# Order of transfers and layout of the score maxima at the seam between two phases of a cross-attention

## The chip, the cores and the metric

The kernel runs on one core of one Trainium2 chip. The time is device microseconds of one execution. A core has TensorE (PE, with its weight loads PEld), VectorE (DVE), ScalarE (ACT), GpSimd (POOL), the sync engine (SP), which only issues transfers here, and 16 DMA engines that all transfers share.

## The reference

Six sublayers over 512 tokens of 512 features, each `x = x + f(layernorm(x))`. The change lies in the first, a cross-attention of 16 heads of 32 features over 8192 context rows, without biases:

```
q, k, v = (heads(a @ W.T) for a, W in ((x, W_q), (ctx, W_k), (ctx, W_v)))
p = softmax(q @ k.T / sqrt(32))
out = merge(p @ v) @ W_o.T
```

The fourth sublayer is another cross-attention over the same context rows with its own weights; the keys and values of its first 512 rows are computed in the first sublayer's stage.

## The kernel before

The first sublayer has two phases, `context_maxima` and `context_mixing`, in one block: each engine has one instruction stream that runs on from one function into the other, held only by semaphores.

**Phase one** goes over the context in 16 chunks of 512 rows (c = 0 to 15), and then once more (c = 16) for chunk 0 with the second layer's weights. In each chunk POOL splits the transposed context into a high and a low part (L371, L373), TensorE makes keys from three split products (L41), ACT and DVE split the keys in two (L345, L409; with bias for c = 16, L348, L413), and SP stores both parts to HBM (L315). Then come the values (L41, copy L358, store L323). Between half products TensorE scores the queries against the keys for the maxima only (L430), ACT takes the excess of one half of the chunk over the other (L333), and DVE adds and keeps the largest per query, head and chunk in `mxc` (L394). The maxima of head groups 2 and 3 of a chunk are taken during the next chunk's keys, so those of chunk 15 fall into c = 16. Between c = 15 and c = 16 the new weights Wk and Wv are loaded into `ctx_raw` (L319, L321) and split by POOL (L381, L383); TensorE waits for Wk before c = 16. Of the second layer's four value products one is made at the end of phase one, three by phase two's TensorE stream (`Q.second_values`).

**Phase two** runs over 64 units: 4 groups of 4 heads by 16 chunks. SP loads a unit's keys (three DMAs, L534) and values (L538) into one of four buffers; POOL fills rows 96 to 127 of the four key buffers with ones once (L553); TensorE makes 16 scores of 128 keys by 512 queries (L633), ACT takes Exp (L569), DVE adds the probabilities (L601, L604), TensorE multiplies them with the values (L654). The queries' tile `qs` has two more rows, 96 and 97, that meet the ones: high and low part of the negative maximum. They are made at the seam: DVE clears `mx`, sets `ones_at`, and reduces `mxc` over the chunks into 128 columns of which 16 are used, so that after the transposes (L620) head j of group g stands on partition 32 j + g; DVE negates and splits (L587 to L591, semaphore `chained`), and eight DMAs, one for each group and part, write the rows into `qs` (L545).

The order on SP is the order of the code: for c = 15 two key stores, Wk, Wv, the value store; for c = 16 two key stores, then the value store, which waits for all 68 value copies; then phase two, whose `after(sp, done)` asks for the first layer's stores and maxima: load 0, the row DMAs, loads 1 to 3, and the rest as buffers come free. Tiles of phase two lie over tiles of phase one that are done with.

Of the kernel before, what the change touches and what calls it, by code (L numbers as in the profile page):

```python
# [29 lines left out]
def f32(ap):  # L30

    return ap.bitcast(F32)
# [68 lines left out]
def after(eng, done):  # L101

    for sem, count in done:
        eng.wait_ge(sem, count)
# [54 lines left out]
class Queries:  # L159

    def __init__(self, nc, s):
        self.qs = s.sb("qs", [P, HEADS // HPG, HPG, TOK], F32R)
        self.mxc = s.sb("mxc", [P, KT, HEADS, CHUNKS], F32)
        self.keys = nc.dram_tensor("ctx_keys", (2, HEADS // HPG, P, CTX + CHUNK), F32).ap()
        self.values = nc.dram_tensor("ctx_values", (HEADS // HPG, CHUNKS + 1, P, KT * P), F32).ap()
        self.bank = s.stack.enter_context(nc.psum_tensor(f"{s.tag}_bank", [P, 8, 512], F32))

def context_maxima(nc, I, keep, block):  # L170
# [8 lines left out]
    with ExitStack() as stack:  # L179
# [25 lines left out]
        Q.stored = [(stacked, 16 * 3 * HPG), (k_stored[1], 16 * CHUNKS), (v_stored[1], 8 * CHUNKS), (v_full, KT * CHUNKS)]  # L205
        Q.second_stored = [(k_stored[0], 16 * CHUNKS + 32), (v_stored[0], 8 * CHUNKS + 16), (second_lo, 2 * KT)]
        Q.max_read = max_read
# [94 lines left out]
        @block.sync  # L302
        def _(sp):
            after(sp, prepared)
            sp.dma_start(bias_k[:], I["L1_xattn_bk"]).then_inc(bias_in, 16)
            for c in range(CHUNKS + 1):
                if c < CHUNKS:
                    first = CHUNK * (c + 1) % CTX
                    for piece in range(2):
                        sp.wait_ge(cut_lo, KT * c + HALF_TILES * (piece + 1))  # L310
                        sp.dma_start(ctx_raw[:, piece], rows(I["ctxT"])[:, HALF_TILES * piece:HALF_TILES * (piece + 1),
                                                                       first:first + CHUNK]).then_inc(ctx_in[piece], 16)
# [12 lines left out]
        @block.scalar  # L325
        def _(act):
# [8 lines left out]
            for c in range(CHUNKS + 1):  # L335
# [50 lines left out]
        def _(dve):  # L386
# [11 lines left out]
            for c in range(CHUNKS + 1):  # L398
                before, own = maxima_of(c)
                for m in range(KT):  # L400
# [92 lines left out]
def context_mixing(nc, I, keep, block):  # L493
# [5 lines left out]
    done = Q.stored + [(Q.max_read, 2 * PAIRS * CHUNKS)]  # L499
    G = HEADS // HPG  # L500
    with ExitStack() as stack:
# [8 lines left out]
        mx = s.sb("mx", [P, KT, P], F32)  # L510
        neg_max = s.sb("neg_max", [P, TOK], F32)
        nm = s.sb("nm", [P, 2, TOK], F32R)
# [4 lines left out]
        maxed, maxima_full, chained, rows_in = s.sem("maxed"), s.sem("maxima_full"), s.sem("chained"), s.sem("rows_in")  # L517
        ring_full, ring_read, pv_full, pv_read = s.sem("ring_full"), s.sem("ring_read"), s.sem("pv_full"), s.sem("pv_read")
        tile_added, sum_full, summed = s.sem("tile_added"), s.sem("sum_full"), s.sem("summed")
        SET_UP = 2 + 2 * (G - 1)  # L520

        @block.sync
        def _(sp):
            after(sp, done)
# [23 lines left out]

        @block.gpsimd
        def _(pool):  # L550
            after(pool, done + Q.second_stored[2:])
            for i in range(NKV):
                nc.gpsimd.memset(f32(ks[i][3 * DH:P, :, :]), 1.0).then_inc(ones_in, 1)  # L553

        @block.scalar
        def _(act):
            after(act, done + Q.second_stored[:1] + Q.second_stored[2:])
            for n in range(UNITS):
                if n == 1:
                    after(act, Q.second_stored)  # L560
# [12 lines left out]
        def _(dve):  # L573
            after(dve, done)
            nc.vector.memset(mx[:], 0.0).then_inc(set_up, 1)
            nc.vector.memset(ones_at[:], 1.0).then_inc(set_up, 1)
            dve.wait_ge(set_up, 2)
# [5 lines left out]
            for t in range(KT):  # L583
                nc.vector.tensor_reduce(mx[:, t, :].rearrange("p (j r) -> p j r", j=HPG)[:, :, 0:G],
                                        mxc[:, t, :, :].rearrange("p (g j) c -> p j g c", g=G), AX.X, ALU.max).then_inc(maxed, 1)
            dve.wait_ge(maxima_full, 1)
            nc.vector.tensor_scalar(neg_max[:], bank[:, 0, :], -1.0, None, ALU.mult).then_inc(chained, 1)  # L587
# [4 lines left out]
            after(dve, Q.second_stored)  # L592
# [79 lines left out]
def rows(ap):  # L672

    return ap.rearrange("(t p) c -> p t c", p=P)
# [1575 lines left out]
```

## Time and profile before

| | us |
|---|---|
| three runs | 1738.14, 1730.19, 1734.38; median 1734.38 |
| profiled execution | 1731.54 |
| its span | 1729.8 |
| PE, DVE, ACT, POOL busy | 1559.3, 1308.5, 1149.4, 266.4 |
| mean granted TensorE clock | 0.941 |

In a line of the order of time, "[3.97 <-issue]" is the idle time of that engine before the line and what ended it; runs of like instructions are merged, and the end of a matmul is modelled.

### The profile page before, as it was taken

How to read it: one execution, taken by the hardware profiler on the slowest of the kernel's cores; microseconds unless marked ns; L12 is line 12 of the kernel's file. 1: busy time of each engine (PE TensorE's matmuls, PEld its weight loads, DVE VectorE, ACT ScalarE, POOL GpSimd, SP SyncE). 2: the span in 40 equal slices, each digit the busy share in tenths (PEclk: the TensorE clock that was granted, in tenths of full speed). 3: DMA queues.
4: the chain of work that ended last, by engine and by line, in shares of the span. 5: the costliest groups of instructions: out<-in, count | busy, mean ns of one | idle time of the engine just before them, and what ended most of it. 6: DMA issues, size and time to landing. Idle time of an engine off the chain costs nothing. (4 is left out here: it accounts for less than half of the span.)

```text
span 1729.8 us, 23902 instructions
## 1 busy us (share of the span) xinstructions
PE 1559.3 (90%) x8246; PEld 907.1 (52%) x8248; DVE 1308.5 (76%) x3124; ACT 1149.4 (66%) x2156; POOL 266.4 (15%) x280
## 2 busy tenths in 40 slices
PE   6799999999999789999999999988966678788798
PEld 5466666666666534444444444436545445544676
DVE  3477777777777469999999999986868685496532
ACT  3466666666666379999999999965756434575431
POOL 3332332332333400000000000003000210410000
PEclk9899999999999979999999999988988859889998
DMA  5442442433434385555555555515200540550320
GB/s 170 147 146 101 143 144 101 147 138 107 147 131 138 121 173 132 127 126 122 126 127 129 131 123 122 128 61 203 89 2 0 146 113 1 136 122 1 122 98 25
DMA packets 107790, 197.26 MB, mean 114 GB/s; under 512 B 9237, under 2 KB 15413, under 8 KB 107158
## 3 DMA queue, kind: packets, MB, share of 16 engines
q1 hardware_dynamic: 107670, 195.73, 39.7%
q8 instruction: 66, 1.08, 0.3%
q14 instruction: 54, 0.44, 0.1%
HBM read 128.36 MB, written 54.56 MB: 106 GB/s over the span
## 5 line engine op out<-in xcount | busy, mean ns | idle before, releaser
L569 ACT ACTIVATE mix_probs<-l0x_bank 128x512 f32<-128x512 f32 x1024 | 509.2, 626 | 26.2 <-PE l0x_bank L633 26.2
L394 DVE CUSTOM_DVE_ANT_0 cm_above<-l0x_bank,cm_above 128x256 f32<-128x256 f32 x1024 | 372.9, 421 | 135.1 <-ACT cm_above L333 135.1
L604 DVE TENSOR_TENSOR mix_psums<-mix_psums,mix_probs 128x2048 f32<-128x2048 f32 x192 | 440.1, 2292 | 20.8 <-ACT mix_probs L569 1.2
L333 ACT ACTIVATE cm_above<-l0x_bank 128x512 f32<-128x512 f32 x512 | 279.3, 600 | 131.7 <-PE l0x_bank L430 131.6
L633 PE MATMUL l0x_bank<-l0x_qs,mix_ks 98*128 98x512 f32 x1024 | 282.6, 418 | 13.5 <-DMA l0x_qs<-mix_nm 13.5
L633 PEld LDWEIGHTS l0x_bank<-l0x_qs,mix_ks 98*128 98x128 f32 x1024 | 184.0, 189 | 178.4 <-ACT mix_probs L569 82.8
L654 PE MATMUL l0x_bank<-mix_probs,mix_v 128*32 128x512 f32 x2048 | 246.5, 599 | 0.0
L41 PE MATMUL l0x_bank<-cm_ctx,cm_wk 128*128 128x512 f32 x816 | 225.1, 413 | 5.4 <-issue 4.0
L41 PE MATMUL l0x_bank<-cm_wv,cm_ctx 128*128 128x512 f32 x816 | 226.5, 414 | 0.0
L41 PEld LDWEIGHTS l0x_bank<-cm_ctx,cm_wk 128*128 128x128 f32 x816 | 143.9, 189 | 62.3 <-issue 37.1
L41 PEld LDWEIGHTS l0x_bank<-cm_wv,cm_ctx 128*128 128x128 f32 x816 | 145.1, 190 | 56.7 <-issue 31.5
L430 PE MATMUL l0x_bank<-cm_k_cut,cm_q_hi 32*128 32x512 f32 x1024 | 133.3, 496 | 12.9 <-POOL cm_k_cut L376 12.9
L654 PEld LDWEIGHTS l0x_bank<-mix_probs,mix_v 128*32 128x32 f32 x2048 | 56.8, 109 | 120.1 <-issue 101.9
L430 PEld LDWEIGHTS l0x_bank<-cm_k_cut,cm_q_hi 32*128 32x128 f32 x1024 | 52.7, 182 | 106.4 <-issue 86.5
L601 DVE TENSOR_TENSOR mix_psums<-mix_probs 128x2048 f32<-128x2048 f32 x32 | 73.2, 2288 | 27.6 <-ACT mix_probs L569 27.2
L371 POOL CAST cm_ctx<-cm_ctx_raw 128x512 fp32r<-128x512 f32 x64 | 39.3, 614 | 342.7 <-DMA cm_ctx_raw<-ctxT 342.7
L903 POOL MEMSET dw_padded<- 32x275 f32 x1 | 0.3, 318 | 564.2 <-POOLq L98 564.2
L394 DVE DVE_READ_ACCUMULATOR2_ANT l0x_mxc<- 128x1 f32 x1024 | 85.4, 83 | 0.0
L373 POOL TENSOR_TENSOR cm_ctx<-cm_ctx_raw,cm_ctx 128x512 fp32r<-128x512 f32 x64 | 82.6, 1291 | 5.1
L358 ACT COPY cm_v<-l0x_bank 128x512 f32<-128x512 f32 x68 | 39.9, 587 | 47.8 <-PE l0x_bank L41 47.8
L345 ACT CAST cm_k_cut<-l0x_bank 128x512 fp32r<-128x512 f32 x64 | 37.6, 587 | 40.1 <-PE l0x_bank L41 40.1
L409 DVE TENSOR_TENSOR cm_k_cut<-l0x_bank,cm_k_cut 128x512 fp32r<-128x512 f32 x64 | 43.9, 686 | 9.8 <-ACT cm_k_cut L345 9.8
(349 smaller groups left out, 1743.0 us busy)
## 6 DMA issues: line engine op xcount, KB each, us to landing
mix_ks<-ctx_keys SPq DMA_DIRECT2D x192, 256.0 KB, 4.3
ctx_keys<-cm_k_cut SPq DMA_DIRECT2D x34, 1024.0 KB, 4.3
cm_ctx_raw<-ctxT SPq DMA_DIRECT2D x34, 512.0 KB, 6.9
ctx_values<-cm_v SPq DMA_DIRECT2D x17, 1024.0 KB, 5.6
mix_v<-ctx_values SPq DMA_DIRECT2D x64, 256.0 KB, 2.7
w_raw<-L_ffn_w SPq DMA_DIRECT2D x8, 1024.0 KB, 9.8
at_ks<-ctx_keys SPq DMA_DIRECT2D x12, 256.0 KB
gu_raw<-L_ffn_w_gate SPq DMA_DIRECT2D x3, 1024.0 KB, 5.3
```

The lines of the kernel that those rows point to most:

```text
L41: ins = pe.matmul(out, w(k), x(k), start=start and n == 0, stop=stop and n == 3 * steps - 1)
L333: nc.scalar.activation(above[n % MX_SLOTS][:], bank[:, b:b + 2, HALF:], ACT.Relu).then_inc(max_cut, 1)
L358: nc.scalar.copy(v[c % 2][:, :, t, :], bank[:, 6 + t % 2, :].rearrange("p (g d) -> p g d", g=KT)).then_inc(v_n, 1)
L373: nc.gpsimd.tensor_tensor(b[1][:, k, :], raw_k, f32(b[0][:, k, :]), ALU.subtract).then_inc(cut_lo, 1)
L394: nc.vector.tensor_tensor_reduce(out=rest, in0=bank[:, b + j, 0:HALF], in1=rest, scale=1.0, scalar=-FAR, op0=ALU.add, op1=ALU.max, accum_o ...
L409: nc.vector.tensor_tensor(k_cut[c % 2][1][:, m, :], bank[:, 6 + m % 2, :], f32(k_cut[c % 2][0][:, m, 0:CHUNK]), ALU.subtract).then_inc(k_l ...
L430: ins = nc.tensor.matmul(bank[:, b + j % 2, :], q_hi[part, g, P * t:P * t + P], k_cut[c % 2][0][part, g, HALF:], start=True, stop=True)
L569: nc.scalar.activation(probs[n % NPROBS][:, j, t, :], bank[:, i % RING, :], ACT.Exp, scale=SCALE).then_inc(ring_read, 1)
L601: nc.vector.tensor_tensor(total[:], p[:, :, 0, :], p[:, :, 1, :], ALU.add).then_inc(tile_added, 2)
L604: nc.vector.tensor_tensor(total[:], total[:], p[:, :, t, :], ALU.add).then_inc(tile_added, 1)
L633: nc.tensor.matmul(bank[:, i % RING, :], ks[n % NKV][0:KROWS, j, t * P:(t + 1) * P], qs[0:KROWS, n // CHUNKS, j, :], start=True, stop=True ...
L654: ins = nc.tensor.matmul(bank[DH * j:DH * j + DH, pv, :], v[n % NKV][:, t, DH * j:DH * j + DH], probs[n % NPROBS][:, j, t, :], start=(c == ...
```

## The change

- SP, c = 15: the load of Wk is issued ahead of the two key stores.
- SP, c = 16: the stores of the second layer's keys and values leave phase one; they are functions that phase two's stream calls, the keys' behind the row DMAs, the values' behind load 3.
- SP, phase two: it starts when chunk 15's products and key stores are done. Loads 0 and 1 come first (the value load of unit 0 waits for the value stores), then the rows in two DMAs, the key store, a wait for the last maxima, loads 2 and 3, the value store, the rest. `ones_in` is waited for by TensorE and no longer by SP.
- POOL: the first two fills with ones no longer wait for the maxima.
- Maxima: `mx` has 16 columns in head order and moves to the first sublayer's tiles; DVE reduces heads 0 to 7 in c = 16 after the second key subtraction, heads 8 to 15 at its end. `neg_max` and `nm` have 16 partitions.
- ACT: one Exp of one column between keys and values of c = 16; unit 1 no longer waits for the second layer's stores. DVE waits for the second keys' stores alone before its first addition.

```diff
@@ Queries.__init__
+        self.mx = s.sb("mx", [P, KT, HEADS], F32)
+        self.warm = s.sb("warm", [P, 1], F32)
+        self.maxed = s.sem("maxed")
...
@@ context_maxima
+        def store_second_keys(sp):
+            for part, made in ((0, k_hi_n), (1, k_lo_n)):
+                sp.wait_ge(made, KT * (CHUNKS + 1))
+                sp.dma_start(Q.keys[part]...[:, :, CTX:], f32(k_cut[CHUNKS % 2][part][:, :, 0:CHUNK])).then_inc(k_stored[CHUNKS % 2], 16)
+        def store_second_values(sp):
+            sp.wait_ge(v_n, KT * (CHUNKS + 1))
+            sp.dma_start(Q.values...[CHUNKS], v[CHUNKS % 2]...).then_inc(v_stored[CHUNKS % 2], 16)
...
-            for c in range(CHUNKS + 1):
+            for c in range(CHUNKS):
...
+                if c == CHUNKS - 1:
+                    sp.wait_ge(cut_lo, KT * (CHUNKS + 1))
+                    sp.dma_start(second_raw, rows(I["L1_xattn_Wk"])).then_inc(second_in, 16)
                 for part, made in ((0, k_hi_n), (1, k_lo_n)):
                     sp.wait_ge(made, KT * (c + 1))
...
                 if c == CHUNKS - 1:
-                    sp.wait_ge(cut_lo, KT * (CHUNKS + 1))
-                    sp.dma_start(second_raw, rows(I["L1_xattn_Wk"])).then_inc(second_in, 16)
                     sp.wait_ge(second_lo, KT)
...
+                if c == CHUNKS:
+                    nc.scalar.activation(Q.warm[:], keep["ones"][:, 0:1], ACT.Exp)
...
+                    if c == CHUNKS and m == 1:
+                        dve.wait_ge(max_read, 4 * quad_number(CHUNKS - 1, 2, 0))
+                        for t in range(KT):
+                            nc.vector.tensor_reduce(Q.mx[:, t, 0:HEADS // 2], mxc[:, t, 0:HEADS // 2, :], AX.X, ALU.max).then_inc(Q.maxed, 1)
                 for quad in own:
                     maxima(*quad)
+            dve.wait_ge(max_read, 2 * PAIRS * CHUNKS)
+            for t in range(KT):
+                nc.vector.tensor_reduce(Q.mx[:, t, HEADS // 2:], mxc[:, t, HEADS // 2:, :], AX.X, ALU.max).then_inc(Q.maxed, 1)
...
@@ context_mixing, sync
-                if n < NKV:
-                    sp.wait_ge(ones_in, n + 1)
-                else:
+                if n >= NKV:
                     sp.wait_ge(ring_full, TILES * (n - NKV + 1))
...
+                if n == 0:
+                    after(sp, Q.values_stored)
...
+            after(sp, Q.ctx_free + Q.keys_stored)
             load(0)
+            load(1)
             sp.wait_ge(chained, 3)
-            for g in range(G):
-                for part in range(2):
-                    r = 3 * DH + part
-                    sp.dma_start(f32(qs[r:r + 1, g, :, :]), f32(nm[g:P:DH, part, :])).then_inc(rows_in, 16)
-            for n in range(1, UNITS):
+            after(sp, Q.stacked)
+            for part in range(2):
+                r = 3 * DH + part
+                sp.dma_start(f32(qs[r:r + 1, :, :, :]).rearrange("o g j t -> o (g j) t"), f32(nm[0:HEADS, part, :])).then_inc(rows_in, 16)
+            Q.store_second_keys(sp)
+            after(sp, maxima_taken)
+            load(2)
+            load(3)
+            Q.store_second_values(sp)
+            for n in range(NKV, UNITS):
+                if n == CHUNKS:
+                    after(sp, Q.second_keys + Q.second_values_stored)
                 load(n)
@@ context_mixing, gpsimd
-            after(pool, done + Q.second_stored[2:])
+            after(pool, Q.ctx_free + Q.second_weights)
             for i in range(NKV):
+                if i == 2:
+                    pool.wait_ge(Q.k_diff, KT * CHUNKS)
+                    after(pool, Q.keys_stored + maxima_taken)
                 nc.gpsimd.memset(f32(ks[i][3 * DH:P, :, :]), 1.0).then_inc(ones_in, 1)
@@ context_mixing, tensor
             after(pe, done)
-            pe.wait_ge(set_up, SET_UP)
-            pe.wait_ge(maxed, KT)
+            pe.wait_ge(Q.maxed, 2 * KT)
             for t in range(KT):
-                ins = nc.tensor.transpose(bank[:, 0, t * P:(t + 1) * P], mx[:, t, :], ident[:])
+                ins = nc.tensor.transpose(bank[0:HEADS, 0, t * P:(t + 1) * P], Q.mx[:, t, :], ident[:])
...
+            pe.wait_ge(set_up, SET_UP)
             pe.wait_ge(chained, 1)
-            pe.wait_ge(rows_in, 16 * 2 * G)
+            pe.wait_ge(rows_in, 16 * 2)
...
+                    if n < NKV:
+                        pe.wait_ge(ones_in, n + 1)
```

## Rows read from the trace of the kernel before

**Rows 1.** Busy time by stretches: length, busy and (count) of each engine, clock, DMA.

```profile
core 0: us, PE busy (x) PEld busy (x) DVE busy (x) ACT busy (x) POOL busy (x), PEclk, DMA share, GB/s
601.00:614.00 13.00, 0.00 (x0) 0.02 (x1) 0.00 (x0) 0.10 (x1) 0.00 (x0) 0.61 0.92 216
...
700.00:1120.00 420.00, 420.00 (x2612) 191.94 (x2616) 403.74 (x180) 400.09 (x805) 0.00 (x0) 1.00 0.53 127
```

**Rows 2.** Order of time, 545 to 574 us: start, length, engine, line, operation.

```profile
546.17 1.29 POOL L373 TENSOR_TENSOR cm_ctx<-cm_ctx_raw,cm_ctx 128x512 fp32r<-128x512 f32 x1
...
549.92 0.56 SPq L319 DMA_DIRECT2D cm_ctx_raw<-L_xattn_Wk  x1
...
559.16 0.61 POOL L381 CAST cm_wk<-cm_ctx_raw 128x512 fp32r<-128x512 f32 x1 [11.00 <-DMA cm_ctx_raw<-L_xattn_Wk]
...
562.50 0.50 PE L430 MATMUL l0x_bank<-cm_k_cut,cm_q_hi 32*128 32x512 f32 x4
...
565.61 1.26 POOL L383 TENSOR_TENSOR cm_wk<-cm_ctx_raw,cm_wk 128x512 fp32r<-128x512 f32 x1
...
566.98 2.90 PE L41 MATMUL l0x_bank<-cm_ctx,cm_wk 128*128 128x512 f32 x6 [3.97 <-issue]
...
570.23 1.66 PE L41 MATMUL l0x_bank<-cm_ctx,cm_wk 128*128 128x512 f32 x6
...
573.12 0.61 POOL L381 CAST cm_wv<-cm_ctx_raw 128x512 fp32r<-128x512 f32 x1 [6.25 <-DMA cm_ctx_raw<-L_xattn_Wv]
```

**Rows 3.** Order of time, 584 to 601 us: the maxima's tail and the second values.

```profile
584.75 3.01 PE L41 MATMUL l0x_bank<-cm_wv,cm_ctx 128*128 128x512 f32 x12
...
587.00 0.74 DVE L413 SCALAR_TENSOR_TENSOR cm_k_cut<-l0x_bank,cm_bias_k,cm_k_cut 128x512 fp32r<-128x512 f32 x1
...
587.80 0.59 ACT L358 COPY cm_v<-l0x_bank 128x512 f32<-128x512 f32 x1 [1.72 <-PE l0x_bank L41]
...
588.85 1.06 DVE L584 TENSOR_REDUCE mix_mx<-l0x_mxc 128x16 f32<-128x256 f32 x3
...
590.06 0.91 PE L620 MATMUL l0x_bank<-top_ident,mix_mx 128*128 128x128 f32 x4 [2.30 <-DVE mix_mx L584]
...
590.62 9.86 PE L41 MATMUL l0x_bank<-cm_wv,cm_ctx 128*128 128x512 f32 x36
...
592.93 0.69 DVE L591 TENSOR_TENSOR mix_nm<-mix_neg_max,mix_nm 128x512 fp32r<-128x512 f32 x1
...
595.07 0.59 ACT L358 COPY cm_v<-l0x_bank 128x512 f32<-128x512 f32 x1 [6.69 <-PE l0x_bank L41]
...
600.52 0.59 ACT L358 COPY cm_v<-l0x_bank 128x512 f32<-128x512 f32 x1 [2.13 <-PE l0x_bank L41]
```

**Rows 4.** Order of time, 601 to 640 us: from the last store to phase two.

```profile
601.13 0.36 SPq L323 DMA_DIRECT2D ctx_values<-cm_v  x1
...
604.85 4.44 SPq L545 DMA_DIRECT2D l0x_qs<-mix_nm  x8
...
614.01 8.01 PE L633 MATMUL l0x_bank<-l0x_qs,mix_ks 98*128 98x512 f32 x16 [13.53 <-DMA l0x_qs<-mix_nm]
...
614.88 1.28 ACT L569 ACT_TABLE_LOAD   x1 [13.78 <-PE l0x_bank L633]
616.17 7.95 ACT L569 ACTIVATE mix_probs<-l0x_bank 128x512 f32<-128x512 f32 x16
625.61 14.93 ACT L569 ACTIVATE mix_probs<-l0x_bank 128x512 f32<-128x512 f32 x30 [1.49 <-PE l0x_bank L633]
```

**Rows 5.** Busy time by stretches, columns as in rows 1: a stop after the first transposes.

```profile
17.00:18.70 1.70, 0.23 (x3) 0.00 (x0) 1.59 (x3) 1.70 (x4) 0.24 (x1) 1.00 0.81 126
```

**Rows 6.** Line L1185 alone by stretches: PE and PEld busy, clock, DMA.

```profile
1191.00:1194.00 3.00, 2.66 (x13) 2.66 (x14) 0.50 0.99 415
1194.00:1196.00 2.00, 0.78 (x5) 0.54 (x3) 0.90 0.04 16
```

**Rows 7.** One line each: ns min/median/max, first and last start in us, shapes.

```profile
L409 DVE TENSOR_TENSOR cm_k_cut<-l0x_bank,cm_k_cut x64: 685/686/692, 35.3 to 548.8; 128x512 fp32r<-128x512 f32 x64
...
L604 DVE TENSOR_TENSOR mix_psums<-mix_psums,mix_probs x192: 2291/2292/2295, 622.7 to 1153.3; 128x2048 f32<-128x2048 f32 x192
```

More of the change, by code:

```diff
@@ L203, in context_maxima @@
         k_diff, max_full, max_cut, max_read = s.sem("k_diff"), s.sem("max_full"), s.sem("max_cut"), s.sem("max_read")
-        Q.stored = [(stacked, 16 * 3 * HPG), (k_stored[1], 16 * CHUNKS), (v_stored[1], 8 * CHUNKS), (v_full, KT * CHUNKS)]
-        Q.second_stored = [(k_stored[0], 16 * CHUNKS + 32), (v_stored[0], 8 * CHUNKS + 16), (second_lo, 2 * KT)]
-        Q.max_read = max_read
+        Q.ctx_free = [(v_full, KT * CHUNKS)]
+        Q.keys_stored = [(k_stored[i], 16 * CHUNKS) for i in range(2)]
+        Q.values_stored = [(v_stored[i], 8 * CHUNKS) for i in range(2)]
+        Q.stacked = [(stacked, 16 * 3 * HPG)]
+        Q.second_keys, Q.second_values_stored = [(k_stored[0], 16 * CHUNKS + 32)], [(v_stored[0], 8 * CHUNKS + 16)]
+        Q.second_weights = [(second_lo, 2 * KT)]
+        Q.max_read, Q.k_diff = max_read, k_diff
+        def store_second_keys(sp):
+            for part, made in ((0, k_hi_n), (1, k_lo_n)):
+                sp.wait_ge(made, KT * (CHUNKS + 1))
+                sp.dma_start(Q.keys[part].rearrange("g p c -> p g c")[:, :, CTX:], f32(k_cut[CHUNKS % 2][part][:, :, 0:CHUNK])).then_inc(k_stored[CHUNKS % 2], 16)
+        def store_second_values(sp):
+            sp.wait_ge(v_n, KT * (CHUNKS + 1))
+            sp.dma_start(Q.values.rearrange("g c p n -> c p g n")[CHUNKS], v[CHUNKS % 2][:].rearrange("p g t d -> p g (t d)")).then_inc(v_stored[CHUNKS % 2], 16)
+        Q.store_second_keys, Q.store_second_values = store_second_keys, store_second_values
         with ExitStack() as early:
@@ L305, in _ @@
             sp.dma_start(bias_k[:], I["L1_xattn_bk"]).then_inc(bias_in, 16)
-            for c in range(CHUNKS + 1):
[L307 to L312, printed above, removed]
+            for c in range(CHUNKS):
+                first = CHUNK * (c + 1) % CTX
+                for piece in range(2):
+                    sp.wait_ge(cut_lo, KT * c + HALF_TILES * (piece + 1))
+                    sp.dma_start(ctx_raw[:, piece], rows(I["ctxT"])[:, HALF_TILES * piece:HALF_TILES * (piece + 1),
+                                                                   first:first + CHUNK]).then_inc(ctx_in[piece], 16)
+                if c == CHUNKS - 1:
+                    sp.wait_ge(cut_lo, KT * (CHUNKS + 1))
+                    sp.dma_start(second_raw, rows(I["L1_xattn_Wk"])).then_inc(second_in, 16)
                 for part, made in ((0, k_hi_n), (1, k_lo_n)):
@@ L498, in context_mixing @@
     qs, mxc, bank = Q.qs, Q.mxc, Q.bank
-    done = Q.stored + [(Q.max_read, 2 * PAIRS * CHUNKS)]
+    maxima_taken = [(Q.max_read, 2 * PAIRS * CHUNKS)]
+    done = Q.stacked + Q.keys_stored + Q.values_stored + Q.ctx_free + maxima_taken
     G = HEADS // HPG
@@ L509, in context_mixing @@
         v = [s.sb(f"v{i}", [P, KT, P], F32) for i in range(NKV)]
-        mx = s.sb("mx", [P, KT, P], F32)
-        neg_max = s.sb("neg_max", [P, TOK], F32)
-        nm = s.sb("nm", [P, 2, TOK], F32R)
+        neg_max = s.sb("neg_max", [HEADS, TOK], F32)
+        nm = s.sb("nm", [HEADS, 2, TOK], F32R)
         ones_at = s.sb("ones_at", [P, G, DH], F32)
@@ L516, in context_mixing @@
         ones_in, set_up = s.sem("ones_in"), s.sem("set_up")
-        maxed, maxima_full, chained, rows_in = s.sem("maxed"), s.sem("maxima_full"), s.sem("chained"), s.sem("rows_in")
+        maxima_full, chained, rows_in = s.sem("maxima_full"), s.sem("chained"), s.sem("rows_in")
         ring_full, ring_read, pv_full, pv_read = s.sem("ring_full"), s.sem("ring_read"), s.sem("pv_full"), s.sem("pv_read")
         tile_added, sum_full, summed = s.sem("tile_added"), s.sem("sum_full"), s.sem("summed")
-        SET_UP = 2 + 2 * (G - 1)
+        SET_UP = 1 + 2 * (G - 1)
         @block.sync
         def _(sp):
-            after(sp, done)
             def load(n):
@@ L556, in _ @@
         def _(act):
-            after(act, done + Q.second_stored[:1] + Q.second_stored[2:])
+            after(act, done + Q.second_weights)
             for n in range(UNITS):
-                if n == 1:
-                    after(act, Q.second_stored)
                 for t in range(KT):
@@ L574, in _ @@
             after(dve, done)
-            nc.vector.memset(mx[:], 0.0).then_inc(set_up, 1)
             nc.vector.memset(ones_at[:], 1.0).then_inc(set_up, 1)
-            dve.wait_ge(set_up, 2)
+            dve.wait_ge(set_up, 1)
             for g in range(G):
@@ L582, in _ @@
                     nc.vector.memset(ones_at[:, g, g + 1:G], 0.0).then_inc(set_up, 1)
-            for t in range(KT):
-                nc.vector.tensor_reduce(mx[:, t, :].rearrange("p (j r) -> p j r", j=HPG)[:, :, 0:G],
-                                        mxc[:, t, :, :].rearrange("p (g j) c -> p j g c", g=G), AX.X, ALU.max).then_inc(maxed, 1)
             dve.wait_ge(maxima_full, 1)
-            nc.vector.tensor_scalar(neg_max[:], bank[:, 0, :], -1.0, None, ALU.mult).then_inc(chained, 1)
+            nc.vector.tensor_scalar(neg_max[:], bank[0:HEADS, 0, :], -1.0, None, ALU.mult).then_inc(chained, 1)
             dve.wait_ge(chained, 1)
@@ L591, in _ @@
             nc.vector.tensor_tensor(nm[:, 1, :], neg_max[:], f32(nm[:, 0, :]), ALU.subtract).then_inc(chained, 1)
-            after(dve, Q.second_stored)
+            after(dve, Q.second_keys)
             for n in range(UNITS):
```

## The prediction

> **What bounds the kernel now.** I read the granted clock and busy time by stretches first, then the order of time around the seam between the two phases, engine by engine. Phase two shows no idle TensorE: from 700 to 1120 us PE is busy all 420 us, ACT 400, DVE 404, at full clock [rows 1]. The change leaves its 64 units alone, so its length should stay. The seam is different. From 601 to 614 us no engine computes, the DMA share is 0.92 and the clock is at its lower level for most of it (mean 0.61) [rows 1]. In the order of time TensorE stops three times on the way there: 3.97 us before chunk 16's first product, 2.30 us before the transposes of the maxima, 13.53 us before the first score, which waits for the DMAs that write the rows of maxima into `qs` [rows 2 to 4]. The reader is to see why the last is so long: the sync queue is strictly in order, and L323, the store of the second layer's values, stands in it ahead of everything that phase two loads. It goes at 601.13, after the last value copy; only then come three key loads, a value load, and the eight row DMAs from 604.85 to 609.29, which share the DMA engines with the store and the loads [rows 4].
>
> **Part 1: weights Wk ahead of the key stores of chunk 15.** The target `ctx_raw` is free when POOL's last L373 ends, 546.17 + 1.29 = 547.46; before, L319 is issued at 549.92, behind two 1 MB stores, and POOL starts on the data at 559.16, 9.2 us later. Wv, a load of the same size with nothing ahead of it, is asked for when POOL's last piece of Wk ends, and POOL idles 6.25 us until it is there. So Wk is usable at 547.5 + 6.2 = 553.7; POOL's eight instructions take 565.61 + 1.26 - 559.16 = 7.7 us and end at 561.4 [rows 2]. TensorE needs them when chunk 15's last maxima end, 562.50 + 0.50 = 563.0: 1.6 us of cover. The stall goes. A half product with its maxima takes (584.75 - 570.23)/7 = 2.07 us in this chunk, and the first one, at the lower clock, took 570.23 - 566.98 = 3.25 [rows 2, 3]. The second half then starts at 563.0 + 2.07 = 565.1, not 570.23: **5.2 us won**. Were Wk as slow as before (9.2), 1.4 us of stall and perhaps the clock's 1.2 would stay. What is moved: the two key stores are issued after Wk, the first some tenths of a microsecond later, the second no later, and their data passes behind 1 MB; only phase two's loads wait for them, after 563. Wv follows second_lo at 561.4, lands at 567.6, is split by 575.4; second values need it at about 579.6.
>
> **Part 2: half of the maxima reduced early.** Four reductions of 128 elements go into DVE's stream of chunk 16. Three of 256 take 1.06 us [rows 3]; half the elements cost between half of 0.35 and all of it, and I take 0.2, 0.8 us for four. DVE idles a little in each step of this chunk, and TensorE runs at most three slots ahead of it, so TensorE is delayed by nothing to 0.8 us. I take **0.5 lost**, nearer the whole, since three slots are less than two steps. The last subtraction, which ends at 587.00 + 0.74 [rows 3], then ends at 587.7 - 5.2 + 0.5 = 583.0.
>
> **Part 3: the tail of the maxima.** Before, 2.3 us pass from there to the transposes (two memsets, four reductions) [rows 3]. The memset of `mx` goes, the one of `ones_at` moves behind the reductions, and four half reductions remain: 0.8 + 0.1, transposes at 583.9. **1.4 won**.
>
> **Part 4: second values.** From the transposes to the last copy of values took 600.52 - 590.06 = 10.5 us; the first of the three products lasted 595.07 - 590.62 = 4.45 us, the next two 2.73 each, since the clock had fallen in the 2.3 us stop [rows 3]. Now the stop is about 0.9 us. In 17.0 to 18.7 us TensorE is idle for all but 0.23 us and the clock stays at 1.00 [rows 5]. So I take full clock: 0.3 + 3 x 2.73 = 8.5, end at 592.4; **1.9 won**. The Trainium skill, "TensorE: Matmul & The Clock Gate", section "Part 4: PE-mode transpose", says that transposes do not count as activity for the clock as other matmuls do; by it the stop would in effect be longer by the four transposes, and 0 would be won here. The trace speaks against that rule: the 16 transposes of L1185 are all that TensorE does in 1191 to 1196; the clock is 0.50 in the first 3 us and 0.90 in the last 2, so it rose on transposes alone [rows 6].
>
> **Part 5: the gap.** The sync queue now stores chunk 15's values at about 563.3 and goes on to load units 0 and 1 (2 MB; the six key loads with no wait on `ones_in`, the first value load after the value store has landed, some 8 us). With about 205 GB/s, what 601 to 614 us moved (216) [rows 1], they need 10 us behind that store and Wv: in by 582. The memsets that fill rows 96 to 127 start on POOL at 575.4, two for these units; the other two, behind the new wait for the maxima, end by 586.3, and units 2 and 3 need them after 606. DVE's chain from transposes to the third `chained` took 592.93 + 0.69 - 590.06 = 3.6 us [rows 3]; 583.9 + 3.6 = 587.5 at most. Two row DMAs in place of eight are issued by 588.6 (4.44/8 = 0.55 each [rows 4]). Landing: before, the last one was out at 609.29 and the score began at 614.01, 4.7 us with 1 MB queued ahead; that is the upper bound, 593.3; the lower one is nothing. TensorE is busy until 592.4, so the rows cost 0 to 0.9; I take 0, as the queue is empty of loads now. Behind the sync engine's wait for `chained` stand the second layer's key stores (2 MB), loads 2 and 3 and the value store. DVE's first add waits for the key stores: 2 MB at 216 GB/s, the mean of that window, are 9.7 us, 598.3; the add is due eight Exps after the first, at 593.0 + 4.0 = 597.0. It may start 1.3 us late, which costs nothing yet: the next to wait for unit 0's adds are the Exps of unit 2, at 609, and three adds take 7. Unit 2's scores are due some 3 us before that; its load, 1 MB behind those 2 MB, is in by 603. If these covers go, the Exps of unit 2 are late one for one.
>
> The table load of 1.28 us before the first Exp [rows 4] moves to ACT's stop ahead of the first second value: there ACT idles 1.72 us before the copy at 587.80 [rows 3], and load and a one-column Exp need about 1.5. Hidden; should the copies ask for another table, or the load stay where it is, it costs 1.3.
>
> So the first Exp starts after the last copy, 592.4 + 0.6 = 593.0, where the trace has 614.88 + 1.28 = 616.17. Last comes the start of phase two: sixteen Exps took 7.95 us and a stop of 1.49 followed, as scores ran at the lower clock [rows 4]; at full clock the stop goes. **15.1 won in the gap** (600.52 to 616.17 was 15.65, of which the copy's 0.6 stays) **and 1.5 in the start.**
>
> **Sum.** 5.2 - 0.5 + 1.4 + 1.9 + 15.1 + 1.5 = 24.6 us (seventeenth Exp at 601.0 for 625.61). The profiled execution took 1731.5, which gives 1706.9; the median of the three runs is 2.8 above it, so 1734.4 - 24.6 = **1710**.
>
> **Rivals.**
> *Clock stays low over the second values.* The stop after chunk 16 still drops it, as 2.3 us did. For it: the stop is not gone. Against: the 1.5 us of idle in rows 5. 1.9 us less: 1712. Chance 0.2.
> *Rows late.* Two DMAs write 32 KB each into one partition, and this write is the slow thing rather than the queue. Then they take what eight took, 614.01 - 604.85 = 9.2 us from the first issue: 587.5 + 9.2 = 596.7, a 4.3 us stop, after which the start is slow again: 5.8 less, 1716. Against: 1 MB lay ahead of them and they were issued over 4.4 us. Chance 0.12.
> *The early Wk does nothing* (DMAs share engines, so the stores beside it slow it just as much): 5.2 less, 1715. Against: Wv too had a 1 MB store right behind it. Chance 0.08.
> *Slower.* The two new tiles stay allocated through both phases and move every later tile by 260 bytes; if DVE reads or writes `probs` and `psums` worse there, the pace of all of phase two follows. Its adds run from 622.7 to 1153.3 [rows 7] and leave DVE 4% spare [rows 1]. Adds 8.6% longer (0.2 us each) lengthen the phase by 4.6% of 531 us and eat the gain; at twice that the time is about 1780. Against: the 16 bytes of `bias_k` stand between the two sets of phase one's tiles, so the sets lie differently to any larger step, and L409 takes 685 to 692 ns on both [rows 7]. Chance 0.03.
>
> **How the numbers follow.** Forecast 0.53, the rivals 0.43 together, 0.04 for what I don't see. The unknown terms (insertion 0 to 0.8, rows 0 to 0.9, table 0 to 1.3) and the scatter of the runs, 1730 to 1738, put the forecast at 1704 to 1714; with the rivals to 1716 the range is 1704 to 1718. Half a percent, 8.7 us, is what a measurement can tell from no change: faster below 1725.7. All cases but the slower one lie under that: faster 0.93, same 0.04, slower 0.03.
>
> **What would show it.** POOL's first L381 near 554 and no TensorE stop near 563; transposes within 1 us after the last subtraction and the granted clock at 1.00 through the second values; the first score right behind the second values, no table load before it; seventeenth Exp near 601, for 625.61; later stages shifted whole. Wrong would be: a new TensorE stop above 2 us between 580 and 605, DVE waiting for key stores, or a phase two longer than before.

## The result and the profile after

The changed kernel takes 1712.28 us, median of four runs (1708.42 to 1716.96), beside 1732.29 for the kernel before (1730.19 to 1738.14): a ratio of 0.988, interval 0.9842 to 0.9918. A second comparison gave 1708.91 against 1735.53, 0.9858 (0.9833 to 0.9883). 1710 had been forecast.

**How the seam is measured.** The profiled execution after took 1716.96 us, the longest of its four, so whole spans mislead. I measure from the start of POOL's last split of chunk 15 (L373 before, L393 after; the anchor) to the start of the 57th Exp, ahead of which both kernels have the same short pause (0.79 and 0.80 us). Before, that Exp is this line of the order of time:

```profile
646.27 15.92 ACT L569 ACTIVATE mix_probs<-l0x_bank 128x512 f32<-128x512 f32 x32 [0.79 <-PE l0x_bank L633]
```

With 546.17 from [rows 2] the distance is 100.10 us. The order of time of the changed kernel over the same seam (lines answering rows 2 to 4; L393 is L373 of before, L401 the split of Wk, L652 the transposes, L573 the rows, L668 the scores, L605 Exp):

```profile
548.11 1.29 POOL L393 TENSOR_TENSOR cm_ctx<-cm_ctx_raw,cm_ctx 128x512 fp32r<-128x512 f32 x1
...
555.93 0.61 POOL L401 CAST cm_wk<-cm_ctx_raw 128x512 fp32r<-128x512 f32 x1 [5.82 <-DMA cm_ctx_raw<-L_xattn_Wk]
...
564.90 1.65 PE L41 MATMUL l0x_bank<-cm_ctx,cm_wk 128*128 128x512 f32 x6
...
577.65 0.50 PE L457 MATMUL l0x_bank<-cm_k_cut,cm_q_hi 32*128 32x512 f32 x2 [0.30 <-DVE l0x_mxc L414]
...
583.51 1.28 ACT L372 ACT_TABLE_LOAD   x1
...
586.08 0.60 PE L652 MATMUL l0x_bank<-top_ident,l0x_mx 128*16 128x128 f32 x4 [0.92 <-DVE l0x_mx L443]
586.43 8.44 PE L41 MATMUL l0x_bank<-cm_wv,cm_ctx 128*128 128x512 f32 x36
...
589.22 1.22 SPq L573 DMA_DIRECT2D l0x_qs<-mix_nm  x2
...
594.71 6.24 PE L668 MATMUL l0x_bank<-l0x_qs,mix_ks 98*128 98x512 f32 x16
594.91 0.59 ACT L378 COPY cm_v<-l0x_bank 128x512 f32<-128x512 f32 x1 [2.14 <-PE l0x_bank L41]
595.39 27.74 ACT L605 ACTIVATE mix_probs<-l0x_bank 128x512 f32<-128x512 f32 x56
...
599.55 2.29 DVE L634 TENSOR_TENSOR mix_psums<-mix_probs 128x2048 f32<-128x2048 f32 x1 [10.37 <-ACT mix_probs L605]
...
623.93 15.89 ACT L605 ACTIVATE mix_probs<-l0x_bank 128x512 f32<-128x512 f32 x32 [0.80 <-PE l0x_bank L668]
```

The distance is 623.93 - 548.11 = 75.82 us, 24.28 less; the sum of the prediction was 24.6. Of the three stops of TensorE before, 3.97, 2.30 and 13.53 us, the first and the last are gone and 0.92 is left of the second; a new one of 0.30 came. The first Exp, which came 70.00 us after the last split (616.17 - 546.17), comes 47.28 after it (595.39 - 548.11). Busy time by stretches, columns as in [rows 1]:

```profile
584.00:598.00 14.00, 13.08 (x56) 9.47 (x54) 4.58 (x19) 5.85 (x12) 3.55 (x2) 1.00 0.49 155
595.39:598.39 3.00, 3.00 (x9) 1.31 (x7) 0.00 (x0) 3.00 (x8) 0.00 (x0) 1.00 0.99 269
598.39:601.39 3.00, 3.00 (x14) 1.14 (x17) 1.83 (x1) 3.00 (x8) 0.00 (x0) 1.00 1.09 230
601.39:604.39 3.00, 3.00 (x23) 1.44 (x15) 2.79 (x3) 3.00 (x7) 0.00 (x0) 1.00 1.08 207
700.00:1100.00 400.00, 400.00 (x2495) 182.79 (x2495) 384.68 (x172) 381.05 (x768) 0.00 (x0) 1.00 0.53 127
1128.56:1715.20 586.64, 467.70 (x2214) 313.01 (x2212) 369.87 (x738) 278.29 (x457) 64.59 (x49) 0.84 0.28 82
```

The clock stays at 1.00 over the second values and the first scores, and phase two runs as it did. The last line, from the last Exp of phase two to the end, holds none of the change's work; the same stretch of the kernel before:

```profile
1151.60:1729.80 578.20, 457.21 (x2214) 307.32 (x2212) 369.69 (x738) 278.07 (x457) 64.39 (x49) 0.86 0.29 83
```

The same 2214 matmuls kept TensorE busy 10.5 us longer, at a lower mean clock, and the stretch took 8.4 us more. That is most of why the first pair of profiles differs by only 14.6 us.

### The profile page after: what moved, and what is told of

The parts are those of the page before. It is cut to its first block and busy times, and to the rows that moved or that the text cites. A ratio compares the mean times of both kernels' runs of the same rounds, so it can differ in the third digit from the quotient of the medians.

```text
span 1715.2 us, 23901 instructions
## 1 busy us (share of the span) xinstructions
PE 1565.3 (91%) x8246; PEld 910.4 (53%) x8248; DVE 1307.1 (76%) x3127; ACT 1149.3 (67%) x2157; POOL 266.4 (16%) x280
## 5 line engine op out<-in xcount | busy, mean ns | idle before, releaser
L605 ACT ACTIVATE mix_probs<-l0x_bank 128x512 f32<-128x512 f32 x1024 | 508.7, 626 | 24.5 <-PE l0x_bank L668 24.5
L637 DVE TENSOR_TENSOR mix_psums<-mix_psums,mix_probs 128x2048 f32<-128x2048 f32 x192 | 440.2, 2292 | 20.7 <-ACT mix_probs L605 0.9
L668 PE MATMUL l0x_bank<-l0x_qs,mix_ks 98*128 98x512 f32 x1024 | 280.0, 414 | 0.0
L668 PEld LDWEIGHTS l0x_bank<-l0x_qs,mix_ks 98*128 98x128 f32 x1024 | 182.4, 188 | 163.9 <-ACT mix_probs L605 82.6
L457 PE MATMUL l0x_bank<-cm_k_cut,cm_q_hi 32*128 32x512 f32 x1024 | 133.9, 496 | 13.4 <-POOL cm_k_cut L396 13.1
L393 POOL TENSOR_TENSOR cm_ctx<-cm_ctx_raw,cm_ctx 128x512 fp32r<-128x512 f32 x64 | 82.6, 1291 | 5.1
```

What stands on the lines that cost most here:

```text
L393: nc.gpsimd.tensor_tensor(b[1][:, k, :], raw_k, f32(b[0][:, k, :]), ALU.subtract).then_inc(cut_lo, 1)
L457: ins = nc.tensor.matmul(bank[:, b + j % 2, :], q_hi[part, g, P * t:P * t + P], k_cut[c % 2][0][part, g, HALF:], start=True, stop=True)
L605: nc.scalar.activation(probs[n % NPROBS][:, j, t, :], bank[:, i % RING, :], ACT.Exp, scale=SCALE).then_inc(ring_read, 1)
L637: nc.vector.tensor_tensor(total[:], total[:], p[:, :, t, :], ALU.add).then_inc(tile_added, 1)
L668: nc.tensor.matmul(bank[:, i % RING, :], ks[n % NKV][0:KROWS, j, t * P:(t + 1) * P], qs[0:KROWS, n // CHUNKS, j, :], start=True, stop=True ...
```

## The experiments

Unless said otherwise each is the changed kernel with one edit; distances start at POOL's last split of chunk 15, as above (47.28 to the first Exp, 75.82 to the 57th).

**The same kernel again.** No edit.

> The changed kernel once more, unaltered. What is open: the seam, from the start of POOL's last context split in chunk 15 to the 57th Exp, shortened by 24.3 us (100.1 to 75.8) between the two profiles, the median of the times by 20.0. Theory (scatter): the seam is again 75 to 77 us, and the other 4 us are TensorE's clock in stages that the change doesn't touch, which differs from execution to execution of one program; over these rounds the difference comes nearer to 24, say 21 to 27, and this profile's later stages differ from the last profile's by microseconds. Rival (given back): the stages after phase two lose about 4 us in each execution because everything starts at another time; the difference stays at 20 and both profiles of the changed kernel show the same loss at the same place.

Measured: 1708.91 us (1703.88 to 1717.82) against 1735.53; the 57th Exp at 75.68, the stretch behind phase two 579.35. The seam repeats to 0.14 us and the stretch behind it moved by 7.3, so the long first profile was an execution's scatter, none of the change's doing.

**Wk behind the key stores again.**

```diff
-                    sp.dma_start(second_raw, rows(I["L1_xattn_Wk"])).then_inc(second_in, 16)
                 for part, made in ((0, k_hi_n), (1, k_lo_n)):
...
+                    sp.dma_start(second_raw, rows(I["L1_xattn_Wk"])).then_inc(second_in, 16)
                     sp.wait_ge(second_lo, KT)
```

> Only the load of Wk goes back behind the two key stores of chunk 15. Theory (each stop is on TensorE's path, and the terms add): POOL starts on Wk 9.2 us after the issue, TensorE stops about 4 us before chunk 16 and its first half product runs at the lower clock; the seam is 5.2 us longer than the changed kernel's 75.8, 80 to 82. Rival (order alone: the row DMAs and phase two's loads set the end, the stops before them are hidden): the seam stays within 1 us.

Measured: 1715.95 us, ratio 0.9895 (0.9875 to 0.9916). The order of time:

```profile
548.35 1.29 POOL L392 TENSOR_TENSOR cm_ctx<-cm_ctx_raw,cm_ctx 128x512 fp32r<-128x512 f32 x1
...
569.04 2.90 PE L41 MATMUL l0x_bank<-cm_ctx,cm_wk 128*128 128x512 f32 x6 [3.97 <-issue]
...
600.75 7.95 ACT L604 ACTIVATE mix_probs<-l0x_bank 128x512 f32<-128x512 f32 x16
...
606.29 3.51 PE L688 MATMUL l0x_bank<-mix_probs,mix_v 128*32 128x512 f32 x16
...
610.27 19.85 ACT L604 ACTIVATE mix_probs<-l0x_bank 128x512 f32<-128x512 f32 x40 [1.56 <-PE l0x_bank L667]
```

The stall of 3.97 us is back to the hundredth, and the first Exp comes at 52.40, 5.12 later: the term of 5.2 is right. The 57th is 6.73 later, since a pause of 1.56 us after 16 Exps came as well, though nothing stands differently there. More on it below.

**The old order of stores and loads; and the new place of one store alone.** The first puts the second layer's stores ahead of load 0 and loads 1 to 3 behind the rows. The second is the kernel *before* with the second layer's value store (1 MB) issued behind the row DMAs, and nothing else.

```diff
@@ changed kernel, sync
+            Q.store_second_keys(sp)
+            Q.store_second_values(sp)
+            after(sp, maxima_taken)
             load(0)
-            load(1)
             sp.wait_ge(chained, 3)
...
@@ kernel before, sync; phase one stores the values for c < CHUNKS only
                     sp.dma_start(f32(qs[r:r + 1, g, :, :]), f32(nm[g:P:DH, part, :])).then_inc(rows_in, 16)
+            Q.store_values(sp, CHUNKS)
             for n in range(1, UNITS):
```

> Only SP's order at the seam goes back: key store and value store of the second layer first, then load 0, the row DMAs (two, as changed), loads 1 to 3. Theory (terms add): the value store goes after the last value copy and holds load 0 and the rows; the first score comes 10 to 13 us after the second values, at the lower clock; no table load; the seam is 11 to 15 us longer than 75.8, 87 to 91. The rest of the gain (Wk, tail, clock) stays. Rival (order alone): the whole gain goes, 98 to 101.

> The kernel before, with one edit: the store of the second layer's values is issued behind the row DMAs in place of ahead of load 0. Nothing else of the change. Theory (terms add): the stop before chunk 16 and the one before the transposes stay; load 0 goes at about 587, the rows follow DVE at 593.6 to 598.1 and land by 601 to 603, where TensorE is done with the second values at 600.5; the table load stays on the path; the seam is 10 to 14 us shorter than 100.1, 86 to 90. Rival (order alone): nearly the whole 24 us come with this edit, 76 to 79.

Measured: 1724.22 us, ratio 0.9941 (0.9919 to 0.9962), and 1721.06, 0.9922 (0.9899 to 0.9944). The order of time of the old order:

```profile
595.86 0.36 SPq L223 DMA_DIRECT2D ctx_values<-cm_v  x1
...
599.63 1.22 SPq L575 DMA_DIRECT2D l0x_qs<-mix_nm  x2
...
607.85 6.61 PE L668 MATMUL l0x_bank<-l0x_qs,mix_ks 98*128 98x512 f32 x16 [12.64 <-issue]
608.73 27.88 ACT L605 ACTIVATE mix_probs<-l0x_bank 128x512 f32<-128x512 f32 x56 [12.90 <-PE l0x_bank L668]
...
614.39 1.92 PE L689 MATMUL l0x_bank<-mix_probs,mix_v 128*32 128x512 f32 x16
...
637.41 7.98 ACT L605 ACTIVATE mix_probs<-l0x_bank 128x512 f32<-128x512 f32 x16 [0.79 <-PE l0x_bank L668]
```

and of the kernel before with the one store moved:

```profile
546.01 1.29 POOL L379 TENSOR_TENSOR cm_ctx<-cm_ctx_raw,cm_ctx 128x512 fp32r<-128x512 f32 x1
...
591.35 0.63 PE L627 MATMUL l0x_bank<-top_ident,mix_mx 128*128 128x128 f32 x4 [2.29 <-DVE mix_mx L591]
591.73 8.44 PE L41 MATMUL l0x_bank<-cm_wv,cm_ctx 128*128 128x512 f32 x36
...
594.95 4.44 SPq L551 DMA_DIRECT2D l0x_qs<-mix_nm  x8
...
600.72 1.64 PE L640 MATMUL l0x_bank<-l0x_qs,mix_ks 98*128 98x512 f32 x6 [0.55 <-issue]
...
602.60 7.95 ACT L576 ACTIVATE mix_probs<-l0x_bank 128x512 f32<-128x512 f32 x16
...
632.54 3.05 ACT L576 ACTIVATE mix_probs<-l0x_bank 128x512 f32<-128x512 f32 x6 [0.80 <-PE l0x_bank L640]
```

With the rest of the change in place, the old order brings a stop of 12.64 us back (57th Exp at 88.95, 13.1 later). Without the rest, moving one store takes the stop from 13.53 to 0.55 (86.53, 13.6 earlier). So the order of the stores decides over the gap, from either side. Even eight row DMAs and the old wide maxima pass almost hidden once the store ahead of them is gone. The medians of the same rounds go the same way: 1715.95 (Wk) and 1724.22 (old order) are 7.0 and 15.3 us above the changed kernel's 1708.91, and 1721.06 is 14.5 below 1735.53.

The store costs more by what it waits for than by its size. It is issued only after the last value copy, and in the order of the code load 0 and the rows stand behind it. Before, the first row goes out 604.85 - 546.17 = 58.68 us after the anchor [rows 2, 4]; with the store moved it goes out at 594.95 - 546.01 = 48.94. That is 9.7 of the 13.1 us by which the first score comes earlier. The other 3.4 lie between the first issue and the first score, 9.16 us before and 5.77 with the store behind the rows.

**No early table load.** The one-column Exp is taken out.

```diff
-                if c == CHUNKS:
-                    nc.scalar.activation(Q.warm[:], keep["ones"][:, 0:1], ACT.Exp)
```

> The changed kernel without the one-column Exp between keys and values of chunk 16. Theory (the table load is then the last thing before the first Exp): load of 1.28 us after the first score, the seam (last context split of chunk 15 to 57th Exp) 1.0 to 1.4 us longer than 75.8. Rival (ACT loads the table while it waits for the value products, so that the early Exp wins nothing): no change within 0.2.

Measured: 1712.42 us, one run. Two lines of its order of time:

```profile
595.19 1.28 ACT L603 ACT_TABLE_LOAD   x1
...
597.14 5.20 PE L666 MATMUL l0x_bank<-l0x_qs,mix_ks 98*128 98x512 f32 x10 [1.18 <-ACT mix_probs L603]
```

The table load stands before the first Exp, which starts at 48.54, 1.26 later; so much the early load is worth. TensorE stands for 1.18 us after its first six scores, as the Exps come late. A pause of 1.87 us after 16 Exps put the 57th 3.2 later, which was not expected.

**All maxima reduced at the end.**

```diff
-                    if c == CHUNKS and m == 1:
...
             for t in range(KT):
-                nc.vector.tensor_reduce(Q.mx[:, t, HEADS // 2:], mxc[:, t, HEADS // 2:, :], AX.X, ALU.max).then_inc(Q.maxed, 1)
+                nc.vector.tensor_reduce(Q.mx[:, t, :], mxc[:, t, :, :], AX.X, ALU.max).then_inc(Q.maxed, 2)
```

> The changed kernel with all sixteen heads reduced after the last subtraction, none early. Theory (the early half costs TensorE about what it saves at the tail): the 0.30 us stop in chunk 16's maxima goes, the stop before the transposes grows from 0.92 to about 1.4, the seam moves by less than 0.3 us from 75.8. Rival (the early half is worth its 0.8 us): 0.5 to 0.8 longer.

Measured: 1714.39 us, one run. Two lines of its order of time:

```profile
583.79 0.60 PE L648 MATMUL l0x_bank<-top_ident,l0x_mx 128*16 128x128 f32 x4 [1.43 <-DVE l0x_mx L439]
...
603.29 4.03 ACT L601 ACTIVATE mix_probs<-l0x_bank 128x512 f32<-128x512 f32 x8 [2.24 <-PE l0x_bank L664]
```

The stop before the transposes is 0.51 longer and the one of 0.30 in chunk 16 is gone; the first Exp comes at 47.02. The same program profiled once more (below) had it at 47.05; the changed kernel's three profiles had 47.28, 47.16 and 46.96, 47.13 on the mean. So reducing half of the heads early saves 0.51 at the end and costs about 0.51 + 0.1 = 0.6 on the way (the three differ by 0.32 among themselves): nothing is won by it. Then a pause of 2.24 us.

**Eight row DMAs; and the rows before the second values.** The first writes the rows in eight DMAs as before, the second makes TensorE wait for them ahead of the second values.

```diff
@@ the first, sync; TensorE's count of rows_in follows
-            for part in range(2):
...
-                sp.dma_start(f32(qs[r:r + 1, :, :, :])..., f32(nm[0:HEADS, part, :])).then_inc(rows_in, 16)
+            for g in range(G):
+                for part in range(2):
...
+                    sp.dma_start(f32(qs[r:r + 1, g, :, :]), f32(nm[HPG * g:HPG * g + HPG, part, :])).then_inc(rows_in, 16)
@@ the second, tensor
-            for t in range(1, KT):
-                Q.second_values(pe, t)
...
             pe.wait_ge(rows_in, 16 * 2)
+            for t in range(1, KT):
+                Q.second_values(pe, t)
```

> The changed kernel with the rows written by eight DMAs (one for each group and part, as before) in place of two, from the same sixteen partitions. Theory (the rows have a margin of about two microseconds behind the second values): issue takes 4.4 us in place of 1.2, the last row lands 2 to 3 us after its issue, at about 596 in the changed kernel's time for 594.7 when TensorE is free; a stop of 1 to 3 us and the seam longer by that. Rival (eight DMAs cost nothing here, as TensorE still covers them): no change within 0.3.

> The changed kernel with TensorE's wait for the rows put ahead of the three second values in place of behind them, so that the landing of the two row DMAs is seen. Theory (the queue was slow, not the write): with an empty queue both rows land 2 to 3 us after the last issue, 3 to 4.5 after the first; TensorE stands from the transposes for 6 to 7.5 us, then second values, partly at the lower clock; the seam 6 to 9 us longer than 75.8. Rival (64 KB into one partition are slow in themselves): 8 to 9 us after the first issue, a stop of 11 us or more, the seam 12 us longer or more.

Measured: 1716.63 and 1719.3 us, one run each. First the order of time with eight, then that with the rows awaited:

```profile
589.43 5.07 SPq L574 DMA_DIRECT2D l0x_qs<-mix_nm  x8
...
596.02 6.15 PE L669 MATMUL l0x_bank<-l0x_qs,mix_ks 98*128 98x512 f32 x16 [0.91 <-issue]
```

```profile
591.39 1.22 SPq L573 DMA_DIRECT2D l0x_qs<-mix_nm  x2
...
595.55 9.89 PE L41 MATMUL l0x_bank<-cm_wv,cm_ctx 128*128 128x512 f32 x36 [6.70 <-issue]
```

Two DMAs are through 595.55 - 591.39 = 4.16 us after the first issue. In the changed kernel that is 589.22 + 4.16 = 593.4, 1.3 us ahead of the first score. Eight take 6.59 and miss it by 0.91; the 57th Exp is 0.9 later. With the old order of stores two took 607.85 - 599.63 = 8.22 us, twice as long, with the store and loads around them. Writing 32 KB into one partition is not slow: the rival of late rows falls. With the rows awaited the 57th Exp starts at 84.20, since the second values now follow the wait.

**Half of a second value product ahead of the transposes.** All maxima are reduced at the end, and TensorE has this order, in which (0,) and (1,) are the first and the last 6 of the 12 matmuls of a product and the transposes stand between them:

```diff
+            Q.second_values(pe, 1, (0,))
...
-            for t in range(1, KT):
+            Q.second_values(pe, 1, (1,))
+            for t in range(2, KT):
```

> The changed kernel with the whole reduction of the last chunk after it (as in e5) and 18 of the 36 matmuls of the second values ahead of the transposes. Theory (the 1.43 us stop before the transposes in e5 is a wait for the last sums, and TensorE has work to put there): that stop is gone, and the first Exp starts 45.8 to 46.4 us after the last context split of chunk 15 starts (47.28 in the changed kernel, 47.02 in e5). The rows then have only half of the second values as cover, 4.2 us: the margin of 1.3 us shrinks to about 0. Rival (the rows now decide): a stop of 0.5 to 1.5 us before the first score, and the first Exp at 46.5 to 47.5. Time: 0 to 1.2 us under the changed kernel, below what the medians can tell.

Measured: 1710.3 us against 1731.8, ratio 0.9868 (0.9852 to 0.9885).

```profile
588.10 0.60 PE L654 MATMUL l0x_bank<-top_ident,l0x_mx 128*16 128x128 f32 x4
588.45 7.09 PE L41 MATMUL l0x_bank<-cm_wv,cm_ctx 128*128 128x512 f32 x30
595.38 6.24 PE L671 MATMUL l0x_bank<-l0x_qs,mix_ks 98*128 98x512 f32 x16
...
605.59 19.84 ACT L606 ACTIVATE mix_probs<-l0x_bank 128x512 f32<-128x512 f32 x40 [1.58 <-PE l0x_bank L671]
```

No stop is left before the transposes or the scores, and the first Exp comes at 46.29, 1 us earlier. The expectation miscounts the edit: 6 of the 36 matmuls stand ahead of the transposes and 30 behind, so the rows keep 7.09 us of cover, not 4.2, and the rival that the rows decide was hardly put to the test. A pause of 1.58 us behind it puts the 57th at 76.45, no better than the changed kernel, and the ratio lies inside that of the changed kernel.

**The pause after 16 Exps: two programs run once more.** No edit: the kernel with all maxima at the end, and the changed kernel, each again.

> The same program as e5. Theory (whether the clock falls while TensorE is paced by the first Exps differs from one execution to the next): no stop over 0.5 us after the first 16 Exps, and the 57th Exp ends near 80.4 us after the anchor, as in the changed kernel. Rival (the short stop before the transposes makes the fall): the stop of about 2.2 us after 16 Exps comes again at a granted clock of 0.50, and the 57th Exp ends near 82.7.

> The changed kernel a third time. Theory (the fall of the clock over the first Exps is a matter of the execution): it may show a stop of 1.3 to 2.3 us after 16 Exps, which its first two profiles did not have; the distance from the last context split to the 57th Exp is then 77 to 78 us, otherwise 75.5 to 76. Rival (the order of the changed kernel keeps the clock up): no stop, 75.5 to 76 again.

(The two distances named in the first, 80.4 and 82.7, are ends of the last Exp with 500 us left off; what it tells apart is their difference.) Measured: 1713.14 and 1708.34 us, one run each. The program that had paused 2.24 us paused not at all (56 Exps in one row, 57th at 75.59), and the changed kernel, which had not paused twice, did so (57th at 76.59). Its order of time and its stretches:

```profile
593.86 7.95 ACT L605 ACTIVATE mix_probs<-l0x_bank 128x512 f32<-128x512 f32 x16
...
599.65 2.72 PE L689 MATMUL l0x_bank<-mix_probs,mix_v 128*32 128x512 f32 x16
...
602.85 19.85 ACT L605 ACTIVATE mix_probs<-l0x_bank 128x512 f32<-128x512 f32 x40 [1.03 <-PE l0x_bank L668]
```

```profile
593.86:596.86 3.00, 3.00 (x9) 1.31 (x7) 0.00 (x0) 3.00 (x8) 0.00 (x0) 1.00 0.98 259
596.86:599.86 3.00, 3.00 (x10) 1.44 (x13) 1.83 (x1) 3.00 (x8) 0.00 (x0) 0.67 1.09 241
599.86:602.86 3.00, 3.00 (x18) 0.81 (x11) 2.79 (x3) 1.97 (x5) 0.00 (x0) 0.76 1.07 229
```

Set these beside the three lines from 595.39 on of the first profile of the same program: the same work, PE busy throughout in both, but here the clock falls, to a mean of 0.67 in the second stretch and 0.76 in the third. So the pause needs no edit: one program has it in one execution and not in the next. Whether the edits that were profiled once with a pause made it likelier is not shown.

## Why the prediction was right, and where not

- **Part 1, Wk (5.2).** Right. The split of Wk starts 555.93 - 548.11 = 7.82 us after the anchor, 12.99 before; the first product of chunk 16 follows without a stop, and undoing it alone costs 5.12. The rival "the early Wk does nothing" falls.
- **Parts 2 and 3, the maxima (-0.5 and 1.4).** The stop before the transposes is 0.92 where 0.9 was forecast. The early half costs TensorE about 0.6, for 0.5 forecast. Against one reduction of all heads at the end, which the prediction did not weigh, the split wins nothing.
- **Part 4, second values (1.9).** The number is near, but the cause is not shown. The clock is 1.00 in 584 to 598 us and the 36 matmuls take 8.44 us, for 3 x 2.73 = 8.2 forecast and 9.86 before [rows 3]; from the transposes to the last copy 8.83 for 10.46: 1.6 won. So the rival of a low clock did not come true. The prediction had put the slow product of before down to the stop of 2.30 us. The kernel before with one store moved has that stop too, 2.29 us, and its 36 matmuls take 8.44 us at a granted clock of 1.00. With the same stop the clock fell in one execution and not in the other. That the shorter stop won the 1.4 us is therefore not shown; it may be that the one profile of before had bad luck. By the Trainium skill, "TensorE: Matmul & The Clock Gate", section "Part 4: PE-mode transpose", transposes do not count as activity for the clock, which was taken to mean 0 here. The runs of the seam do not test that rule: the stop and the transposes are 0.92 + 0.35 = 1.27 us here, less than the 1.47 us of idle at a clock of 1.00 in [rows 5].
- **Part 5, the gap (15.1).** Right. The rows are in 1.3 us before they are needed, by the 4.16 us of the run that waited for them, and the table load is hidden, worth the 1.26 forecast as 1.3. DVE's first add starts 599.55 - 595.39 = 4.16 us after the first Exp; it was allowed 1.3 us of lateness and has next to none. From the last copy to the first Exp pass 595.39 - 594.91 = 0.48 us where 15.65 passed before: 15.2 won.
- **The start of phase two (1.5).** This is the step that failed: "at full clock the stop goes". The clock is full when the scores begin, but need not stay so. Nor is it the scores that make the stop: with the old order of stores they ran at the lower clock and no stop followed (last section). Before, it was the first products with the values, which the next scores stand behind on TensorE; they took 3.10 us where later ones took 1.92. Of the ten profiles of the changed kernel and of its variants in which TensorE reached the scores at full clock (all but the old order of stores), five have a pause of 1.03 to 2.24 us after 16 Exps, 1.66 on the mean of the five, and both programs that were profiled more than once did the one and the other. So about 0.8 us of the 1.49 are left on average, and not quite half of the term is won. The three profiles of the changed kernel are 24.28, 24.42 and 23.51 under the one profile of before.
- **Slower through moved tiles.** Refuted: L637, the add that was L604, takes 2291/2292/2295 ns (least, median, most of 192), the same as in [rows 7], and the stretch from 700 to 1100 us has no idle TensorE.

What the parts are worth on their own, at the first Exp, if they add: 13.4 for the place of the value store (602.60 - 546.01 = 56.59 for 70.00), 5.1 for Wk, 1.3 for the table load, which leaves 22.7 - 19.8 = 2.9 for the maxima and the second values, 2.8 by the prediction. That the whole sum, 24.6, met 24.28 so closely is partly luck. The 1.4 us of the second values and the 1.5 of the start hang on the clock: the one profile of before had both falls, and the first profile of the changed kernel had neither.

What stays open is why the clock falls in one execution and not in the next, whether an edit makes that likelier, and whether TensorE could be kept from it; no run here took the wait on Exp away.

## What to carry to other kernels

Where one engine issues all transfers in order, list them by who waits first: one store of 1 MB that nobody waited for, ahead of 64 KB of rows that TensorE did wait for, cost 13 of the 24 us here, and moving it is a small edit. Look at what such a transfer waits for itself: some 10 of the 13 us came from rows that were issued late, behind a store that had to wait for the last copy. Measure such a change between two instructions that frame it, since the stretches around it can move by 7 us from one execution to the next. Count a gain that hangs on the clock as a chance, and only the waits removed as won.

## What the hardware showed that was not expected

The granted clock can fall while the trace shows no idle TensorE. In the first six microseconds of phase two TensorE is paced by Exp (9 and 10 matmuls in the first two stretches of 3 us in the third profile of the changed kernel, 18 in the next), and there the clock fell in five of ten profiles. In one of the five, that without the early table load, TensorE had stood for 1.18 us first; the other four show no idle. Busy does not mean full work there: twelve matmuls of the second values take 2.73 us, where 9 or 10 scores filled 3 us, so by an estimate from these numbers a part of what the trace counts as busy is waiting for Exp.

The clock need not fall in a stop of 2.3 us either. Before, it was 0.50 in 591 to 593 us, right after the stop of 2.30 us; with one store moved it stayed at 1.00 after a stop of 2.29:

```profile
589.00:601.00 12.00, 9.16 (x42) 7.37 (x42) 4.92 (x16) 2.35 (x4) 6.94 (x4) 1.00 0.76 214
```

In these runs a low clock over the first scores costs only if it lasts into the first products with the values. With the old order of stores the granted clock was 0.59 on the mean of the first six microseconds, so at 1.2 GHz for most of them, and no pause followed:

```profile
608.73:614.73 6.00, 6.00 (x19) 4.25 (x22) 1.84 (x1) 6.00 (x13) 0.00 (x0) 0.59 1.08 231
```

There the first 16 such products took 1.92 us (614.39), as at full clock. Elsewhere they took 2.72 us (third profile of the changed kernel) or 3.51 (Wk behind the stores), 0.80 and 1.59 more. The next scores, behind them on TensorE, came late by about that: the pauses were 1.03 and 1.56 us. In the kernel before they took 1.18 more, and the pause was 1.49 [rows 4]:

```profile
621.95 3.10 PE L654 MATMUL l0x_bank<-mix_probs,mix_v 128*32 128x512 f32 x16
```
